# Quantised attention: code transposes in two groups, constant products at two places a step, scores over 32 rows, turned operands staged by ScalarE

### What is the reference?

```python
def quant_act(x, alpha, zp, nbits):
    qn, qp = (-2 ** (nbits - 1), 2 ** (nbits - 1) - 1)
    zp_r = round_ste(zp)
    xq = round_ste(jnp.clip(x / alpha + zp_r, qn, qp))
    return (xq - zp_r) * alpha
...
q = quant_act(q, q_alpha, q_zp, NBITS_W) * SCALE
k = quant_act(k, k_alpha, k_zp, NBITS_W)
v = quant_act(v, v_alpha, v_zp, NBITS_W)
attn = jnp.einsum('bhnd,bhmd->bhnm', q, k)
attn = jax.nn.softmax(attn, axis=-1)
attn = quant_act(attn, attn_alpha, attn_zp, NBITS_ATT)
out = jnp.einsum('bhnm,bhmd->bhnd', attn, v)
```

### What was edited?

Five edits, all in the quantised attention. The transposes of the codes (`pt_b`) are called in two groups, the first before and the second after the scores of heads 2 and 3. A new function `busy_b` makes products of constants, whose results nobody reads, at two places of a step. The scores multiply over 32 rows instead of 8; the rows beyond the eight hold zeros in the padded query operand. ScalarE copies the turned operands in place of VectorE, except for the first group. VectorE copies its half of the codes four steps after they were scored instead of three.

```diff
@@ ScalarE, step n @@
                     if j == 1 and n >= 3:
                         codes_half(n - 3)
+                    if j == 1 and n % TB == 2 and n // TB + 1 < B * 4:
+                        act.wait_ge(sem["tB"], n // TB + 2)
+                        nc.scalar.activation(staged[:, (n // TB + 1) % 2, :], ps16[:, 7, 0:1024], ACT.Copy)\
+                            .then_inc(sem["stagedB"], 1)
@@ VectorE, step n @@
-                        if half == 0 and n >= 3:
-                            codes_half(n - 3)
+                        if half == 0 and n >= 4:
+                            codes_half(n - 4)
...
-                    if n % TB == 2 and n // TB + 1 < B * 4:
-                        stage_b(n // TB + 1)
                 if n == B * H:
                     rates(n - 1)
+                    codes_half(n - 4)
@@ TensorE @@
-                    r = slice(32 * j, 32 * j + 2 * HQ)
+                    r = slice(32 * j, 32 * j + 32)
...
-            def pt_b(m):
-
-                for i in range(2):
+            def busy_b(n, second):
+
+                if n >= B * H - 6:
+                    return
+                if n % TB == 2 or (n % TB == 1 and second):
+                    for _ in range(9):
+                        M(ps[:, 6, 400:512], ones16[:, :], ones16[:, 0:1].to_broadcast([P, 112]), start=True, stop=True)
+                else:
+                    pe.wait_ge(sem["stagedB"], (n + 1) // TB + 1)
+                    for _ in range(2):
+                        M(ps[:, 7, :], ones16[:, :], ones16[:, 0:1].to_broadcast([P, 512]), start=True, stop=True)
+
+            def pt_b(m, halves):
+
+                for i in halves:
...
                 if 3 <= n < B * H + 3:
-                    pt_b(n - 3)
+                    pt_b(n - 3, (0,))
+                busy_b(n, False)
                 if n < B * H:
                     s_b(n, (2, 3))
+                if 3 <= n < B * H + 3:
+                    pt_b(n - 3, (1,))
+                if n < B * H:
                     if n % TB == 1 and n // TB + 1 < B * 4:
                         if n // TB + 1 == 4:
                             parts_b(1)
                         group_T(n // TB + 1, 7, padq, padk, 4, "tB", ident16[:, :], ps16)
                 if n >= 4:
                     pv_b(n - 4)
+                busy_b(n, True)
```

### What did one profiled run look like?

How to read it: one execution, slowest core, us unless ns; L and a number is a source line. 1 busy time by engine, 2 the same in 40 slices (tenths; PEclk the granted TensorE clock), 3 DMA queues, 4 the chain that set the end, 5 groups by cost and what they waited for, 6 DMA issues and landing times.

```text
span 717.2 us, 13437 instructions
## 1 busy us (share of the span) xinstructions
PE 586.4 (82%) x4976; PEld 346.9 (48%) x4976; DVE 507.4 (71%) x946; ACT 471.1 (66%) x1150; POOL 237.0 (33%) x270
## 2 busy tenths in 40 slices
PE   7479997587698998898887978877789879777985
PEld 3222224145445665565564545433567653456763
DVE  6785243965689898987687668179973659986563
ACT  5449997765286887786245546567677649668752
POOL 6022005301188897785232000000354200045400
PEclk9769998889855555558599989899899999989998
DMA  8600000000000000000000000000000000000001
GB/s 302 196 1 1 1 1 2 0 0 1 0 1 2 1 1 1 1 3 1 1 1 2 1 2 1 2 0 0 2 2 3 1 1 0 1 2 2 3 1 30
DMA packets 9348, 10.28 MB, mean 14 GB/s; under 512 B 2906, under 2 KB 8004, under 8 KB 9156
## 3 DMA queue, kind: packets, MB, share of 16 engines
q1 hardware_dynamic: 9284, 9.43, 4.0%
HBM read 8.91 MB, written 0.52 MB: 13 GB/s over the span
## 4 chain that ended last, share of the span: by engine, by line
PE 42%; DVE 37%; ACT 10%; issue 6%; POOL 3%; DMA 1%; DVEq 0%; ACTq 0%; POOLq 0%
PE ps L1804 4%; PE ps L1637 4%; ACT arena L682 3%; PE ps L1791 3%; DVE s_nmB L1261 3%; PE ps L1982 3%; PE ps L1708 3%; DVE s_dss L1427 2%; PE ps L1680 2%; POOL arena L492 2%; DVE s_nmD L1537 2%; PE ps L1934 2%; PE ps L2261 2%; PE ps L2251 2%; DVE arena L1455 2%
## 5 line engine op out<-in xcount | busy, mean ns | idle before, releaser
L492 POOL TENSOR_SCALAR arena<-arena,s_rB,s_zpu 128x512 uint8<-128x512 f32 x128 | 113.4, 924 | 34.4 <-DVE s_rB L1195 34.2
L720 ACT ACTIVATE arena<-ps,s_nmB 128x512 f32<-128x512 f32 x128 | 86.6, 683 | 30.8 <-DVE s_nmB L1261 30.1
L1261 DVE TENSOR_REDUCE s_nmB<-ps 128x2 f32<-128x1024 f32 x64 | 77.3, 1218 | 8.9 <-PE ps L1791 8.7
L1643 PE MATMUL ps<-ones 128*128 128x512 f16 x164 | 48.9, 452 | 20.5 <-ACT s_rn L673 3.6
L682 ACT ACTIVATE arena<-ps 128x1024 f32<-128x1024 f32 x64 | 60.9, 1026 | 6.2 <-PE ps L1692 6.2
L1331 DVE TENSOR_REDUCE s_nmx<-ps 128x2 f32<-128x1024 f32 (+1 forms) x64 | 49.7, 819 | 14.1 <-PE ps L1913 13.7
L1804 PE MATMUL ps<-cst,arena 128*128 128x128 f32 x256 | 58.1, 403 | 0.5 <-ACT arena L712 0.5
L1791 PE MATMUL ps<-staged 8*128 8x512 f16 x128 | 45.6, 568 | 10.3 <-ACT arena L720 9.3
L1804 PEld LDWEIGHTS ps<-cst,arena 128*128 128x128 f32 x256 | 46.8, 211 | 13.7 <-POOL arena L492 7.0
L547 POOL COPY arena<-arena 64x512 f32<-64x512 f32 x16 | 11.6, 723 | 100.8 <-PE ps L2127 98.6
L1537 DVE TENSOR_REDUCE s_nmD<-ps 128x4 f32<-128x512 f32 x32 | 22.1, 689 | 30.6 <-PE ps L2165 28.1
(11 more groups left out here) (370 smaller groups left out, 1534.3 us busy)
## 6 DMA issues: line engine op xcount, KB each, us to landing
w_d<-in_wqkv SPq DMA_DIRECT2D x2, 768.0 KB
vec<-in_vec SPq DMA_DIRECT2D x1, 1200.0 KB, 10.4
vec<-in_vec SPq DMA_DIRECT2D x1, 960.0 KB, 8.4
w_h<-in_w SPq DMA_DIRECT2D x2, 341.0 KB
x_tok<-in_x SPq DMA_DIRECT2D x1, 512.0 KB, 4.0
arena<-in_w_f SPq DMA_DIRECT2D x2, 256.0 KB, 7.9
rope<-in_rope SPq DMA_DIRECT2D x1, 512.0 KB, 9.0
w_do<-in_wo SPq DMA_DIRECT2D x2, 256.0 KB
```

Source lines behind the costliest of these rows:

```text
L492: nc.gpsimd.tensor_scalar(u8[:, n % 4, j // 2, :, 2 * (j % 2)], prob[:, n % 2, j * 512:j * 512 + 512], sm("rB", 8)[:, c:c + 1], sm("zpu", ...
L720: nc.scalar.activation(prob[:, n % 2, j * 512:j * 512 + 512], ps[:, j, :], ACT.Exp, bias=sm("nmB", 8)[:, c:c + 1], accum_out=sm("sumB", 8) ...
L1261: free(V.tensor_reduce(sm("nmB", 8)[:, c:c + 2], ps[:, 2 * half:2 * half + 2, :], X, ALU.max, negate=True), "maxB")
L1643: M(ps[:, 5, :], ones16[:, :], ones16[:, 0:1].to_broadcast([P, 512]), start=True, stop=True)
```

### How long did it take before?

| | us |
|---|---|
| median of 3 runs | 720.65 (718.44 to 725.46) |
| the profiled execution, its own time | 719.11 |
| its span | 717.2 |
| PE busy in the span | 586.4 (82%) |
| DVE busy | 507.4 (71%) |
| ACT busy | 471.1 (66%) |
| POOL busy | 237.0 (33%) |

### What happened to the run time?

Change in run time: +1.4%.

The changed kernel takes 733.19 us (median of 4, 730.04 to 736.56) against 720.54 us (median of 4) for the kernel before: a ratio of 1.0136, 95% interval 1.0088 to 1.0184. It is slower by 12.7 us.

What follows compares the result with a forecast made beforehand. With TensorE's clock up, GpSimd was to bound the step at 3.79 us. Some 9 us of TensorE stalls could go, VectorE taking back about half, its moved copy giving under 1: 4 us off, 716.5 us, range 707 to 731.

Steps and rivals of the forecast that it cites:

- GpSimd sets the step at 3.79 us: Quantised attention: with TensorE's clock up, GpSimd's four quantisations in 3.52 us and a 0.27 gap set each step.
- a relief of the second scores: Quantised attention: splitting the transposes makes the second scores wait for one group only; no separate size given.
- The clock: Quantised attention: the likeliest case has added constant products hold TensorE's clock near 2.4 GHz, against a granted 0.50.
- TensorE's own work: Each step: TensorE's own work falls from about 3.7 to 1.9 us; added products cost at most 1.2.
- What the clock is worth: Where TensorE stalls broke in: some 9 us can go, VectorE's single jobs take back about half; 4 us off.
- The strongest way to the other side: Clock stays 0.50, four products cost 1.8 us, TensorE's step is 5.5: about 757 us; slower by over 1%: 0.22.
- The staging by ScalarE and the 32 rows: Moving a 0.68 us copy in four steps off VectorE gives under 1 us; 32 score rows got no separate gain.

### Why was the prediction wrong?

**The main cause.** The forecast was 716.5 us, within 707 to 731; the kernel takes 733.19. The new order of the work, the transposes in two groups together with VectorE's copy one step later, closes a circle between VectorE and TensorE that has to be run once in every step. With that order alone put into the kernel before, it took 735.59 us (1.0158 of before, 1.0110 to 1.0207); with that order alone taken out of the changed kernel, it took 720.98 us (0.9967, 0.9938 to 0.9995). One turn is VectorE's copy of the codes 0.67, transposes 0.63, value products 0.38, constant products 0.45, two scores 0.34, maxima and rates with the gaps some 1.6: 4.06 us a step at the full clock, where GpSimd would need 3.79 for its four quantisations and the gap between steps. Every fourth step takes 0.45 more for the turned operands, and the one behind it about 0.28 more, where ScalarE copies them. Four steps in a row take 16.99 us, against 15.13 in the kernel before where its steps follow closely. Over 32 steps that would be some 15 us, by these numbers an estimate; the stage was 12.7 us longer in the profiled executions, as the kernel before has slower stretches too.

**The step that failed: "GpSimd sets the step at 3.79 us".** The forecast added up what each engine has to do in a step, found GpSimd the longest once TensorE's clock rises, and took the split of the transposes for a relief of the second scores. It left out VectorE's later copy altogether. The second transposes write the bank that this copy empties. Before, the copy of step n-4 was done a step earlier than TensorE needed the bank. Now it stands behind the first maxima of the same step, and TensorE's queue behind the transposes holds the first scores of the next step, whose maxima VectorE must make before its next copy. No engine is full: from 257 to 313 us, at the full clock, TensorE is busy 5.12 to 6.86 us in each 8. From 195 to 345 us TensorE's transposes waited 27 times for VectorE's copy, 25.9 us in all; in the kernel before no such wait was among the longer ones. The Trainium skill, TensorE: Matmul & The Clock Gate, section "Architectural detail: the array is 16× 32×32, not 1× 128×128", says that ScalarE's and VectorE's queues are strictly first in, first out. The trace agrees: with the copy alone put back to its earlier step and the transposes still split, VectorE's second maxima stood behind a copy that waited 0.66 us for the transposes, the step was 4.37 us, and the kernel took 744.76 us.

**The clock: right for most of the stage.** The forecast said that the products would hold TensorE near 2.4 GHz. The granted clock is 1.00 from 257 to 313 us, where it was mostly 0.50 before, but it fell to 0.64 from 233 to 241 us and was 0.51 from 313 to 345; the mean of the stage is 0.82, against 0.55 before. Without any products it was 0.50 again, and the kernel took 734.97 us. The Trainium skill, TensorE: Matmul & The Clock Gate, section "What's actually happening", says that the throttled state is the default and that activity releases it. Under the new order the trace agrees, 1.00 with the products and 0.50 without; but in the kernel before the clock stayed at 0.50 from 241 to 249 us with TensorE busy for all 8 us.

**TensorE's own work: under-sized.** The forecast had it fall from about 3.7 to 1.9 us a step, which with at most 1.2 of products is 3.1. With the order of before and the products kept, TensorE was busy 22.85 of the 24 us from 249 to 273 at a clock of 1.00, about 3.6 of a step of 3.78. In the chains two scores took 0.34 us at the full clock against 0.54 at the low one, four transposes 0.63 against 1.09 and the value products 0.38 against 0.41 to 0.52, so the work did not halve. It stayed below GpSimd's 3.79, so this miss alone did not move the time.

**What the clock is worth: not decided.** The forecast gave it 4 us net. With the order of before and the products, the rows and the staging kept, the kernel was faster by 0.3%, which is 2.4 us, with 0.4 to 4.5 us as the interval; the forecast's 4 lie near its upper end. The gain was not traced to a place: in the profiled executions the stage was no shorter, 132.7 us against 131.5. GpSimd runs at 3.78 us a step in its middle, as it partly did before, the clock was 0.85 on the mean from 200 to 332 us, and once GpSimd stands still for 2.67 us behind a single job of VectorE.

**The strongest way to the other side: wrong mechanism.** It had the clock stay at 0.50 under the added products and the kernel at 757 us. The kernel is slower, though with the clock up. Something like that way was seen in another kernel: with both transposes together, as before, and only the copy late, the clock was 0.50 to 0.53 from 217 us on, one turn of the circle held all the products and took 6.69 us, and the kernel took 795.26 us.

**The staging by ScalarE and the 32 rows.** The forecast gave the staging under 1 us and the rows nothing. The two were not run one by one. Together, under the new order and without products, they left the time where it was (734.97 us with them, 735.59 without), and the clock at 0.50 in both. At the full clock the staging showed in the changed kernel: the step that holds ScalarE's copy of 1.03 us took 4.34 us instead of 4.06, which over seven such steps is an estimate of up to 2 us, above the forecast's 1. No run put the staging alone back.

### What carries over to other kernels?

When work is moved between steps, do not only add up the engines: follow one buffer round, from the copy that empties it to the write that waits for it, through everything that stands behind that write in its engine's order, back to the copy. If the way comes back within the same step, its length is the step, however idle the engines are. And a higher TensorE clock can give back only time in which TensorE stands on the chain; here GpSimd's 3.79 us a step was already in reach at the low clock, as the chain of the kernel before shows from 296 to 314 us.

### What did the runs show of the hardware?

In the kernel before, TensorE's granted clock stayed at 0.50, which is 1.2 GHz, from 241 to 249 us, although the engine was busy for all of those 8 us; in the changed kernel it was 1.00 there, with the engine busy for 6.28 us. And the same constant products did not raise the clock in every order of the work: with both transposes together and the copy late it was 0.50 from 263 to 293 us, where the changed kernel had 1.00. Why it held in one order and not in the other was not tried.
